# Key and value products of a latent attention contracted over 128 rows with zero-padded weights, in place of 64 rows

## What was changed

The weights of the second projection get two full tiles of 128 partitions: in the first, the key weights stand on partitions 0 to 63 and zeros below; in the second, zeros stand on partitions 0 to 63 and the value weights below. VectorE writes the zeros at its start. Both products then read all 128 rows of `cT`, and TensorE waits for the zeros ahead of the key tiles.

```diff
-        fkv = sb("fkv", [P, D], F32)
+        fkv = sb("fkv", [P, 2, D], F32)
...
+        s_pad = sem("latent_weights_padded")
...
-                (fkv[DC:2 * DC, :], f_wv),
+                (fkv[DC:2 * DC, 1, :], f_wv),
...
             V.memset(vp[1][:, :, :, DH:VM], 1.0).then_inc(s_ini, 1)
+            V.memset(fkv[DC:2 * DC, 0, :], 0.0).then_inc(s_pad, 1)
+            V.memset(fkv[0:DC, 1, :], 0.0).then_inc(s_pad, 1)
...
-                for w_, raw in [(fq[:, c_, :], hT[:, 0, c_ * D:(c_ + 1) * D]) for c_ in range(CT)] + [(fkv[0:DC, :], hT[0:DC, 1, 0:D])]:
+                for w_, raw in [(fq[:, c_, :], hT[:, 0, c_ * D:(c_ + 1) * D]) for c_ in range(CT)] + [(fkv[0:DC, 0, :], hT[0:DC, 1, 0:D])]:
...
                 elif t < 7:
                     emptied(("proj", m, 4))
                     f = t - 5
-                    last = MM(o, fkv[0:DC, f * P:(f + 1) * P], cT[0:DC, 0, :], start=True, stop=True)
+                    pe.wait_ge(s_pad, 2)
+                    last = MM(o, fkv[:, 0, f * P:(f + 1) * P], cT[:, 0, :], start=True, stop=True)
                 else:
                     emptied(("proj", m, 4))
                     for j in range(2):
                         tt = 2 * (t - 7) + j
-                        last = MM(o[:, j * D:(j + 1) * D], cT[DC:2 * DC, 0, tt * P:(tt + 1) * P], fkv[DC:2 * DC, :],
+                        last = MM(o[:, j * D:(j + 1) * D], cT[:, 0, tt * P:(tt + 1) * P], fkv[:, 1, :],
                                   start=True, stop=True)
```

## The computation

```python
def _L0_ffn_ref(src, Wq, Wk_c, Wv_c, Wk, Wv, Wo, ...):   # DC = D // 4 = 64
    q = (src @ Wq).reshape(Bb, Tt, H, DH).transpose(0, 2, 1, 3)
    k = (src @ Wk_c @ Wk).reshape(Bb, Tt, H, DH).transpose(0, 2, 1, 3)
    v = (src @ Wv_c @ Wv).reshape(Bb, Tt, H, DH).transpose(0, 2, 1, 3)
    sin, cos = _rope_sincos(Tt, DH)
    q = _apply_rope(q, sin, cos)
    k = _apply_rope(k, sin, cos)
    attn = jnp.einsum('bhqd,bhkd->bhqk', q, k) / np.sqrt(DH).astype(np.float32)
    attn = jax.nn.softmax(attn, axis=-1)
    sa = jnp.einsum('bhqk,bhkd->bhqd', attn, v)
    sa = sa.transpose(0, 2, 1, 3).reshape(Bb, Tt, C) @ Wo
    ...
```

## Where the time went without the edit

| quantity | value |
|---|---|
| time, median of 3 | 772.41 us (770.4 to 772.54) |
| span of the profiled execution | 772.3 us |
| busy PE / PEld / DVE / ACT / POOL | 740.2 / 337.3 / 506.3 / 416.7 / 218.1 us |
| chain that ended last | PE 75%, DVE 13%, ACT 5%, issue 3% |
| mean granted TensorE clock | 0.993 |
| 64-row key products (L1594) | 16 records, mean 641 ns |
| 64-row value products (L1599) | 32 records, mean 402 ns |

### Profiler output for the unedited kernel

One profiled execution on the slowest core, in us unless ns is written; L12 is line 12 of the kernel. 1 busy time (PEld: TensorE's weight loads), 2 busy tenths in 40 slices (PEclk: granted clock), 3 DMA queues, 4 the chain that ended last, 5 costly groups with the idle time before them and its releaser, 6 DMA issues.

```text
span 772.3 us, 10339 instructions
## 1 busy us (share of the span) xinstructions
PE 740.2 (96%) x3512; PEld 337.3 (44%) x3512; DVE 506.3 (66%) x743; ACT 416.7 (54%) x800; POOL 218.1 (28%) x327
## 2 busy tenths in 40 slices
PE   8799999999999999999999999999999999999995
PEld 5442343243233233233423332333544756468884
DVE  5499848956978878887797789771566222532554
ACT  4356868777767776875775867666211121222111
POOL 5242133214305414313321420010104631400444
PEclk9899999999999999999999999999999999999998
DMA  8518433316214514512331232005102564000011
GB/s 263 180 42 264 107 109 125 81 34 202 70 42 150 152 42 113 155 49 77 121 91 42 97 110 67 18 2 163 56 1 93 188 203 156 19 1 0 31 39 42
DMA packets 51891, 73.31 MB, mean 95 GB/s; under 512 B 7808, under 2 KB 42880, under 8 KB 51840
## 3 DMA queue, kind: packets, MB, share of 16 engines
q1 hardware_dynamic: 47248, 63.80, 28.3%
q0 software_dynamic: 2816, 8.46, 2.9%
q10 hardware_dynamic: 1776, 0.40, 0.3%
HBM read 45.04 MB, written 27.33 MB: 94 GB/s over the span
## 4 chain that ended last, share of the span: by engine, by line
PE 75%; DVE 13%; ACT 5%; issue 3%; DMA 2%; SPq 0%; POOL 0%; POOLq 0%; DVEq 0%; ACTq 0%
PE ps L1540 35%; PE ps L1699 12%; PE ps L1735 11%; PE ps L1671 10%; DVE negm L1187 8%; ACT hS L931 3%; PE ps L1535 2%; DVE bst L1065 2%; PE ps L1599 1%; PE ps L1685 1%; DMA rows<-in_L_xattn_wq_dram 1%; DMA scrq<-mix 1%; PE ps L1630 1%; PE ps L1594 1%; DMA w<-scrq 0%
## 5 line engine op out<-in xcount | busy, mean ns | idle before, releaser
L1187 DVE TENSOR_REDUCE negm<-ps 128x2 f32<-128x1024 f32 x256 | 303.5, 1220 | 75.8 <-PE ps L1671 68.0
L931 ACT ACTIVATE hS<-ps 128x512 f32<-128x512 f32 x512 | 280.7, 604 | 113.7 <-PE ps L1735 111.7
L1735 PE MATMUL ps<-w 98*128 98x512 bf16 x512 | 169.3, 383 | 5.4 <-DVE qk L1120 1.9
L1671 PE MATMUL ps<-w 96*128 96x512 bf16 x512 | 154.0, 382 | 9.4 <-DVE negm L1187 4.9
L1699 PE MATMUL ps<-hS,mix 128*17 128x512 f32 x1024 | 134.7, 598 | 0.2
L1735 PEld LDWEIGHTS ps<-w 98*128 98x128 bf16 x512 | 43.7, 96 | 156.3 <-ACT hS L931 96.3
L1671 PEld LDWEIGHTS ps<-w 96*128 96x128 bf16 x512 | 47.4, 98 | 62.3 <-DVE negm L1187 12.8
L1388 DVE SCALAR_TENSOR_TENSOR ctxs<-qk,ps 128x512 f32<-128x512 f32 x32 | 22.0, 688 | 72.9 <-ACT qk L967 45.9
L967 ACT ACTIVATE qk<-ps 128x512 f32<-128x512 f32 x32 | 19.1, 597 | 76.1 <-PE ps L1540 73.3
L1540 PE MATMUL ps<-w,hS 128*128 x256 | 55.6, 379 | 0.0
L1540 PEld LDWEIGHTS ps<-w,hS 128*128 128x128 f32 x256 | 48.6, 190 | 7.0 <-issue 0.5
(11 more groups left out here) (218 smaller groups left out, 876.4 us busy)
## 6 DMA issues: line engine op xcount, KB each, us to landing
w<-scrq SPq DMA_DIRECT2D x32, 384.0 KB, 4.3
scrk<-mix SPq DMA_DIRECT2D x24, 256.0 KB, 2.3
scrq<-mix SPq DMA_DIRECT2D x16, 384.0 KB, 3.4
w<-scrk SPq DMA_DIRECT2D x32, 192.0 KB, 2.9
scrq<-mix SPq DMA_DIRECT2D x24, 256.0 KB, 2.6
w<-scrk SPq DMA_DIRECT2D x32, 128.0 KB, 3.0
w<-in_L_ffn_W_experts_dram SPq DMA_DIRECT2D x8, 512.0 KB, 8.1
mix<-scrf SPq DMA_DIRECT2D x4, 528.0 KB, 3.8
```

The lines of the kernel that those rows point to most:

```text
L931: nc.scalar.activation(prob[:, kt % PROB_SLOTS, s % HG, :], slot_bank(("unit", u)), ACT.Exp, scale=SC).then_inc(s_exp, 1)
L1187: V.tensor_reduce(negm[:, gi % 2, h, 2 * t2:2 * t2 + 2], ps[:, bank:bank + 2, :], AX.X, ALU.max, negate=True).then_inc(s_re, 1)
L1671: last = MM(ps[:, bank + t, :], qs[0:STK, g, h, tt * P:(tt + 1) * P], ks[0:STK, g, h, :], start=True, stop=True)
L1735: MM(o, ks[:, g, h, kt * P:(kt + 1) * P], qs[:, g, h, :], start=True, stop=True).then_inc(s_sT, 1)
```

## Timing with the edit

Change in run time: -0.25%.

The changed kernel took 769.74 us (median of 22 runs, 767.67 to 771.82), the kernel before 771.18 us (22 runs, 769.83 to 772.54). The medians differ by 1.4 us. The ratio taken over all runs is 0.9975 with a 95% interval of 0.9965 to 0.9984, which stands for 1.9 us saved, with 1.2 to 2.7 us possible.

The account below looks back on a forecast made before the run. The prediction took TensorE to set the pace where the change acts: 0.29 + 0.29 + 0.09 = 0.67 us per instance, times four 2.7 us, 0.4 of it lost to VectorE; 772.4 - 2.3 = 770.1 us, range 768.9 to 772.1.

Parts of the forecast that it names:

- the mechanism: At TensorE's switch of row counts around 64-row tiles, a weight load is not hidden behind the matmul before it: 0.29 us.
- The rival of f32 weights or of a freshly written tile: f32 weights of a tile ScalarE just wrote delay loads, or VectorE's order shifts; nothing saved, near 772.9 us, no separate chance.
- The second key tile, 0.29 us: On the chain on TensorE: 0.19 us in the tile plus 0.10 in front, 0.29 us too much per instance.
- The first key tile, nothing: This tile lies beside the chain, which is on VectorE there, so no saving was counted.
- The first value tile, 0.29 us: On the chain on TensorE: its 1.06 us was said to have the second key tile's excess, 0.29 us per instance.
- The last value tile, 0.09 us: Behind the 17-column products of L1699, where a full-row tile pays too: about 0.96 us against 1.07, counted as 0.09.
- The loss of 0.4 us to VectorE: Of 2.7 us, an estimated 0.4 is lost because VectorE's maximum searches and rotations hold the chain between the tiles.
- The zero fills and the wait, nothing: Two 64 x 256 fills come at VectorE's start while it waits for inputs; TensorE's new wait is long satisfied.

## Afterwards

### Why the prediction was right, and where three of its terms were not

**The outcome and its cause.** The forecast was 770.1 us, 2.3 us less than before, in a range of 768.9 to 772.1; the kernel took 769.74 us, at a ratio of 0.9975 (0.9965 to 0.9984), which is 1.9 us less. The main cause is that TensorE no longer goes from products over more rows to products over 64 rows and back: a weight load at such a change is not hidden behind the matmul ahead of it. From the first changed tile to the last, the stretch shrank from 198.42 to 196.51 us, which is 1.91 us and accounts for the whole saving. With the zero fills, the padded weights and the wait alone the stretch took 198.39 us and the time stayed the same (ratio 1.0003, 0.999 to 1.0016).

That the forecast time came within 0.4 us is in part luck. It started from 772.4 us, the median of three runs, while 22 runs of the same kernel have 771.2 us. From there the forecast saving of 2.3 us leads to 768.9 us, the lower edge of the range. What the forecast had right is the mechanism and, but for 0.4 us, the size of the saving.

**The mechanism.** The prediction read it from the starts of matmuls: a 64-row f32 key tile of two records held TensorE for 1.05 us, with 0.10 us more than usual in front of it, where full-row products of that length take 0.86. After the change the tile takes 0.87 us and the 0.10 us in front is gone. The loss of 0.29 us splits by the length of the loads. Going in, an f32 load of 0.19 us lay bare: 0.10 us of it in front of the tile, and the first record of a tile took 0.10 us more than the others (693 against 589 ns for keys, 480 against 376 ns for values). Coming out, a bf16 load of 0.10 us lay bare. It is paid per change and not per matmul: the value tile with four records loses the same as the key tile with two.

The Trainium skill, TensorEngine Tiling (Array Packing), section "Key Properties", says that a change of tiling mode, as opposed to one of tile, drains the TensorE. The same page of the Trainium skill lists tiles of 64 rows as a mode beside 128 rows in its section "Available Configurations". This case's traces agree as far as a late weight load shows it: about 0.1 us for a bf16 load, either way, and 0.2 us for an f32 load going in. The Trainium skill, TensorE: Matmul & The Clock Gate, section "The mechanism" under row and column tiling, says that TensorE pulls a weight load ahead when its row group does not conflict or when it goes to the background weight buffer, and in its list of what overlaps it says that loads overlap with matmuls in flight only when the row group differs. The traces here contradict the "only": the load of a key tile over 128 rows starts at 232.45 us, ahead of its own matmul at 232.60, behind a matmul over 98 rows, both from partition 0. It is the loads at a change to 64 rows that don't overlap.

**The rival of f32 weights or of a freshly written tile.** The prediction named as its strongest way to lose that the loads are late because their weights are f32 and ScalarE has just written them, and put 772.9 us on it without a working. That rival does not hold. The padded tiles read the same f32 operands as before, the latents that ScalarE wrote among them, and behind a score tile their loads start ahead of their matmuls. And a run of bf16 score products shows the price without f32: cut from 96 to 64 rows, 256 pairs of them in a stream of 98-row products made the kernel 21.4 us slower (793.16, one run, against 771.78 us), with 0.10 us more going in and 0.10 coming out. Cut to 80 rows they cost nothing to be seen (771.17 against 773.13 us, one run each). The other half of that rival, that VectorE's work shifts and TensorE waits more for it, did not come about either: the chain's stretch on VectorE ahead of the second key tile took 4.13 us before (231.14 to 235.27) and 4.14 after (228.24 to 232.38).

**The second key tile, 0.29 us: right.** With the key tiles alone over 128 rows the stretch lost 1.20 us, 0.30 per instance.

**The first key tile, nothing: right.** It got shorter by 0.08 us (1.05 to 0.97), and TensorE then waited that much longer for VectorE's rotation: the idle time before the score tile ahead of the second key tile went from 0.49 to 0.59 us.

**The first value tile, 0.29 us: too large, it was 0.19.** The tile and its front did get 0.29 us shorter, but the two score matmuls behind it, on the way to the next product, went from 0.44 to 0.54 us (236.94 to 237.48). The second one's weight load comes after 0.43 us of idle time, at 237.25 us, as ScalarE's exponential, which has to empty its bank, ends at 237.19. ScalarE's copy of the value products and its exponentials had not moved forward as far as TensorE had. With the value tiles alone over 128 rows the stretch lost 0.77 us, 0.19 per instance.

**The last value tile, 0.09 us: wrong, it was nothing.** It comes behind the 17-column products, so its slow entry stays, which the prediction saw. It set the 1.07 us of the chain, which end with the tile, against about 0.96 us for a padded tile from start to next start, and counted 0.09. That is the exit, and the exit did get shorter: the next matmul starts 0.97 us after the tile's start and no longer 1.06. But the chain goes on through ScalarE's copy of the values, which waits for the end of the tile, and that stands at 1.07 us in both chains.

**The loss of 0.4 us to VectorE: wrong, it was nothing, and 0.8 us were lost elsewhere.** The forecast terms on the chain came to 0.67 us per instance, 2.7 in all. What arrived is 0.29 + 0.19 + 0 = 0.48 us per instance, 1.9 in all. The missing 0.8 us is 0.4 to ScalarE's exponential and 0.4 in an exit that no consumer waits for; nothing on the chain went to VectorE. Taking off 0.4 us for the wrong reason brought the forecast saving to 2.3 us, nearer to the measured 1.9.

**The zero fills and the wait, nothing: right.** The fills took 0.27 us each at 2.05 and 2.43 us, before VectorE's inputs were there, and TensorE's wait for them came over 200 us later.

### What to carry to other kernels

In this kernel a product over 64 rows that stood alone in a stream of larger ones cost more than the same product padded with zero rows: look in the timeline for a weight load that starts together with its matmul instead of ahead of it, and count the changes to 64 rows and back, not the matmuls. Before counting the gain, see for each tile who reads its end: a saving at a tile's exit only counts if the chain goes on to TensorE's next matmul. For a change of 0.2%, the distance between two marks in the trace, close around the changed work, tells more than the time, whose runs spread by 4 us here. Part of that spread goes with the granted clock at other places: among 25 runs of the kernel before, 769.9 us came with a mean clock of 0.997 and 774.1 us with 0.993.

### What the runs showed of the hardware

- Between matmuls over 80, 96, 98 and 128 rows the next weight load starts ahead of its matmul, behind the one in flight; going to 64 rows and coming back it does not. The price is about the length of that load (128 columns each): 0.10 us for bf16, going in or coming out, and 0.20 us for f32 going in.
- Among 64-row matmuls in a row the loads are hidden again: of the four records of a 64-row value tile the first took 480 ns and the median was 376.
- Products in 17-column strips came with such a price as well: a pair of 96-row matmuls takes 0.53 us ahead of them instead of 0.44, and an f32 tile behind them 0.97 us instead of 0.87. A tile behind such products gains only at its exit from being padded.
- Fewer rows do not make a matmul shorter: over 512 columns in bf16 the mean was 382 ns at 64 and at 96 rows.
